# Two context transposes moved across a stage boundary, and the last eviction given to VectorE

## The edit

The two PSUM banks that `finish_layer0` used as `turn_ps` are now the first of the two score buffers of `attend_layer0`, allocated around both stages. TensorE makes transposes 0 and 1 at the end of `attend_layer0`, behind its last products, once the last scores have been masked. `finish_layer0` starts with the copies of these. In the last unit ScalarE no longer scales: VectorE multiplies and adds in four instructions, one for each of the four query tiles (128x64).

```diff
+EARLY_TURNS = 2
...
+def turn_context(nc, c, context, turn_ps, k):
+
+    to = turn_ps[:, k % 2].rearrange("p (c t q) -> p c t q", c=FC, t=2)
+    for fc in range(FC):
+        for t in range(2):
+            mm = nc.tensor.transpose(to[:, fc, t, :], context[:, 2 * k + t, fc * P:(fc + 1) * P], c.ident[:])
+    return mm
...
-        s_ps = [ps(f"s_ps{i}", [P, KT, QG], F32) for i in range(S_RING)]
+        s_ps = [turn_ps] + [ps(f"s_ps{i}", [P, KT, QG], F32) for i in range(1, S_RING)]
...
+            pe.wait_ge(masked, UNITS)
+            for k in range(EARLY_TURNS):
+                turn_context(nc, c, context, turn_ps, k).then_inc(turned, 1)
+            pe.wait_ge(turned, EARLY_TURNS)
+
...
             def scale(u):
-                if u % NCH not in BY_SCALAR:
+                if u % NCH not in BY_SCALAR or u == UNITS - 1:
                     return
...
-                if j in BY_SCALAR:
+                if j in BY_SCALAR and u != UNITS - 1:
                     dve.wait_ge(scaled, scaled_count(u))
                     nc.vector.tensor_tensor(to, parts, to, ALU.add).then_inc(evicted, 1)
                     return
...
-        turn_ps = [ps(f"turn_ps{i}", [P, FC, 2, P], F32) for i in range(2)]
+        turn_ps = [turn_bank[:, i].rearrange("p (c t q) -> p c t q", c=FC, t=2) for i in range(2)]
...
-            turn(0)
             for k in range(CHUNKS - 1):
-                turn(k + 1)
+                if k + 1 >= EARLY_TURNS:
+                    turn(k + 1)
                 project(k)
...
             def copy_context(k):
-                act.wait_ge(turned, k + 1)
+                if k >= EARLY_TURNS:
+                    act.wait_ge(turned, k + 1 - EARLY_TURNS)
```

More of the change, by code:

```diff
@@ L505, in _, with attend_layer0 @@
             dve.wait_ge(v_split, NT // 2)
-def attend_layer0(nc, c, l0, context, staging, x, w, N):
+def turn_context(nc, c, context, turn_ps, k):
[4 more added lines that the diff above has]
+    return mm
+def attend_layer0(nc, c, l0, context, turn_ps, staging, x, w, N):
     NQ, NCH = N // QG, N // CHUNK
@@ L537, in attend_layer0 @@
         evicted = sem("evicted")
+        turned = sem("turned")
         block = ctx.enter_context(nc.Block())
@@ L695, in _, with finish_layer0 @@
                                         ALU.subtract).then_inc(rest_ready, 1)
-def finish_layer0(nc, c, l1, context, staging, N):
+def finish_layer0(nc, c, l1, context, turn_bank, staging, N):
     NT = N // P
@@ L735, in finish_layer0 @@
         v1_ps = [ps(f"v1_ps{i}", [P, 512], F32) for i in range(2)]
-        spread_ps = ([bank[:].rearrange("p c t q -> p (c t q)") for bank in turn_ps]
+        spread_ps = ([turn_bank[:, i] for i in range(2)]
                      + [bank[:].rearrange("p t f -> p (t f)") for bank in o_ps])
@@ L824, in turn @@
             def turn(k):
[L825 to L831, removed]
+                pe.wait_ge(turned_copied, k - 1)
+                turn_context(nc, c, context, turn_bank, k).then_inc(turned, 1)
             def project(k):
@@ L1572, in program @@
             project_layer0(nc, c, l0, tokens, xT, adjT, weights, N)
-            attend_layer0(nc, c, l0, tokens, staging, x, weights, N)
+            turn_banks = ctx.enter_context(ExitStack())
+            turn_ps = turn_banks.enter_context(nc.psum_tensor("turn_ps", [P, KT, QG], F32))
+            attend_layer0(nc, c, l0, tokens, turn_ps, staging, x, weights, N)
         l1 = Layer1(nc, ctx, tokens, N)
-        finish_layer0(nc, c, l1, tokens, staging, N)
+        finish_layer0(nc, c, l1, tokens, turn_ps, staging, N)
+        turn_banks.close()
         attend_layer1(nc, c, l1, staging, src_rows, out, N)
```

## The computation

```python
# layer 0, per batch: N=2048, F=256, H=4, Dh=64, Nc=8 chunks of 256 keys
scores = clip(einsum('bhnd,bhjcd->bhnjc', q, kc) / sqrt(Dh), -10, 10)
scores = where(mask == 0, -10.0, scores)
attn = softmax(scores, axis=-1)                  # within each chunk
ctx = einsum('bhnjc,bhjcd->bhnd', attn, vc)      # summed over chunks
out = layernorm(ctx @ Wo.T + bo + x) * gamma + beta
x = layernorm(x + out)
# layer 1
q = x @ W
e = leaky_relu(e_src[:, :, None] + e_dst[:, None, :]); e = where(adj > 0, e, -9e15)
x = layernorm(x + elu(softmax(e) @ q))
```

## Where the time went without the edit

| | before |
|---|---|
| time, median of 3 runs | 518.84 us (517.35 to 520.83) |
| time of the profiled execution | 520.16 us |
| span of its slowest core, core 1 | 518.4 us |
| TensorE, VectorE, ScalarE, GpSimd busy | 91%, 86%, 82%, 55% of the span |
| mean granted TensorE clock, core 1 | 0.965 |

### One profiled run, no edit

How to read it: one execution, slowest core, us unless ns; L and a number is a source line. 1 busy time by engine, 2 the same in 40 slices (tenths; PEclk the granted TensorE clock), 3 DMA queues, 4 the chain that set the end, 5 groups by cost and what they waited for, 6 DMA issues and landing times. The chain is left out here.

```text
span 518.4 us, 18824 instructions; the slowest of 8 cores (510.2 to 518.4 us)
## 1 busy us (share of the span) xinstructions
PE 472.9 (91%) x8145; PEld 370.8 (72%) x8145; DVE 446.8 (86%) x829; ACT 425.2 (82%) x792; POOL 282.8 (55%) x240
## 2 busy tenths in 40 slices
PE   4998997999999999999999979897788999999990
PEld 1554542777777777777777768666788999999990
DVE  0668997999999999999999957983999899999995
ACT  2575994999999999999999962474999999967935
POOL 1559664999999999999999944740000000000011
PEclk9998997999999999999999989999789899999996
DMA  6999970000000000001700000000202002000004
GB/s 164 313 326 321 338 241 1 1 3 4 1 3 2 3 3 1 3 3 32 201 2 3 3 2 1 0 3 0 86 4 83 4 4 87 4 4 5 4 4 162
DMA packets 13635, 31.46 MB, mean 61 GB/s; under 512 B 2480, under 2 KB 7792, under 8 KB 13168
## 3 DMA queue, kind: packets, MB, share of 16 engines
q1 hardware_dynamic: 12528, 28.15, 17.2%
q0 software_dynamic: 1024, 2.10, 1.3%
HBM read 26.02 MB, written 2.13 MB: 54 GB/s over the span
## 5 line engine op out<-in xcount | busy, mean ns | idle before, releaser
L694 POOL TENSOR_TENSOR attend_rest<-attend_probs 128x1024 f16<-128x1024 f32 (+1 forms) x128 | 210.9, 1680 | 12.6 <-ACT attend_probs L618 12.5
L643 DVE SCALAR_TENSOR_TENSOR attend_probs<-attend_s_ps,layer_clip_mask 128x1024 f32<-128x1024 f32 x128 | 156.5, 1224 | 13.8 <-PE attend_s_ps L577 13.8
L618 ACT ACTIVATE attend_probs<-attend_probs 128x1024 f32<-128x1024 f32 x128 | 144.1, 1126 | 10.9 <-DVE attend_probs L643 10.8
L577 PE MATMUL attend_s_ps<-staging_memory,layer_k_parts 128*128 128x512 f16 x512 | 133.3, 385 | 4.5 <-PEq L163 3.8
L627 ACT ACTIVATE attend_o_ps<-attend_o_ps,attend_inverse 128x64 f32<-128x64 f32 x448 | 106.2, 351 | 0.2 <-DVE attend_inverse L650 0.2
L602 PE MATMUL attend_o_ps<-layer_v_split,attend_probs 128*128 128x64 f16 x896 | 95.4, 195 | 0.0
L601 PE MATMUL attend_o_ps<-layer_v_split,attend_probs 128*128 128x65 f16 x896 | 95.1, 192 | 0.0
L604 PE MATMUL attend_o_ps<-layer_v_split,attend_rest 128*128 128x65 f16 x896 | 94.8, 191 | 0.0
L601 PEld LDWEIGHTS attend_o_ps<-layer_v_split,attend_probs 128*128 128x128 bf16 x896 | 87.3, 101 | 7.2
L602 PEld LDWEIGHTS attend_o_ps<-layer_v_split,attend_probs 128*128 128x128 bf16 x896 | 83.2, 97 | 7.2
L604 PEld LDWEIGHTS attend_o_ps<-layer_v_split,attend_rest 128*128 128x128 f16 x896 | 83.5, 99 | 0.0
(11 more groups left out here) (139 smaller groups left out, 869.7 us busy)
## 6 DMA issues: line engine op xcount, KB each, us to landing
project_adj_in<-adjT SPq DMA_DIRECT2D x32, 512.0 KB, 8.0
project_xT_in<-xT SPq DMA_DIRECT2D x4, 512.0 KB, 8.0
layer_k_parts<-project_k_split POOLq DMA_DIRECT2D x32, 64.0 KB, 6.0
staging_memory<-in_x SPq DMA_DIRECT2D x4, 512.0 KB, 9.7
attend_src_row<-src_rows SPq DMA_DIRECT2D x2, 1024.0 KB, 4.9
out<-staging_memory SPq DMA_DIRECT2D x4, 512.0 KB, 3.0
layer_src_row<-src_rows SPq DMA_DIRECT2D x1, 1024.0 KB, 7.0
project_wq_in<-in_Wq SPq DMA_DIRECT2D x1, 258.0 KB, 12.3
```

What stands on the lines that cost most here:

```text
L577: mm = nc.tensor.matmul(s_ps[u % S_RING][:, kt, :], l0.k_parts[:, h, keys], l0.q_parts[:, g, h, part], start=part == 0, stop=part == 1)
L618: nc.scalar.activation(probs[u % P_RING][:], probs[u % P_RING][:], ACT.Exp, bias=EXP_BIAS, scale=SCALE).then_inc(probs_ready, 1)
L643: nc.vector.scalar_tensor_tensor(out=probs[u % P_RING][:], in0=s_ps[u % S_RING][:], scalar=-RAW_CLIP, in1=l0.clip_mask[:, KT * j:KT * (j + ...
L694: nc.gpsimd.tensor_tensor(rest[u % P_RING][:, :, start:], words[:, :, start:], halves[:, :, 2 * start + 1::2], ALU.subtract).then_inc(rest ...
```

## Timing with the edit

New time over old: 0.9971, so close to no change.

The changed kernel takes 518.07 us (median of 22 runs) beside 519.08 us for the kernel before on the same chip (also 22). The ratio is 0.9971, with a 95% interval of 0.9958 to 0.9984: 0.8 to 2.2 us faster, most likely 1.5. In some executions of any kernel one die is slowed by some per cent; these are left out of every ratio and mean here, and so are two cores of such a die in one experiment's profile.

The account below looks back on a forecast made before the run. The prediction took a chain of latencies to bound the boundary: about 0.8 us gained there plus 0.3 us counted for the clock, so 1.1 us less than 518.84, 517.7 us, with a range of 515.8 to 519.5.

Parts of the forecast that it names:

- The handover: At the boundary into `finish_layer0`, transposes leave the path between block start and first copy: about 0.8 us gained.
- ScalarE's wait: At the same boundary, a wait of ScalarE falls away, perhaps 0.1 us more beside the 0.67 us of transposes.
- The last eviction: In the last unit, VectorE's four 128x64 operations, at most 0.21 us each, end at about 305.6 us as before: no gain.
- the transposes fit into TensorE's idle time: Eight transposes, 1.06 us, fit behind the last product inside 2.47 us of idle time and end before VectorE does.
- an earlier projection carries through to the end: VectorE waits 2.49 us for TensorE before its first residual add, so an earlier first projection should shorten the whole kernel.
- The way to the other side: Four operations take 0.42 us each, block opens 0.85 us later, clock's fall lasts as long or longer: about 519.3 us.
- The clock: After the boundary, the fall to 1.2 GHz shrinks or goes: one to two microseconds, chance one in three, counted 0.3 us.

## Review

### Why the prediction was right, and what it leaves open

The forecast was a gain of 1.1 us, so no change by 1%; 1.0 us in the medians and 0.8 to 2.2 us by the ratio were measured. The main cause shows in the traces of all cores: the first projection of `finish_layer0` starts 3.24 us after the last product of `attend_layer0`, and not 3.84 to 3.88 (4.16 on one core). That is 0.62 us on most cores. What the times show beyond it is not shown to be the clock's.

- **The handover, forecast at 0.8 us (0.67 for the transposes and 0.1 for ScalarE's wait), was 0.62.** ScalarE starts its copy with the block's opening instead of 0.67 us after it. With the transposes made early but the old eviction kept, the first projection started after 3.16 us instead of 3.86: 0.70 us, so the wait brought 0.03 us and not 0.1. The new eviction took 0.07 us back, because the block opens later by as much. With that eviction alone, in an otherwise unchanged kernel, this delay appeared by itself (2.54 us of waiting instead of 2.47).
- **The last eviction, forecast to gain nothing and to end at the same moment, cost 0.07 us.** The four operations of 128x64 took 0.86 us together, beside an estimate of at most 0.84, and VectorE ended 2.00 us after the last product instead of 1.92. Taking ScalarE off the last unit brought nothing, since four small operations last as long as a wait of 0.40 us and an addition of 0.42.
- **That the transposes fit into TensorE's idle time** held: they end 0.91 us after the last product, 1.09 us before VectorE. But the idle time left behind them was forecast at about 1.9 us and was 2.33, since they ended 0.2 us earlier than forecast and the first projection came later than forecast.
- **That an earlier projection carries through to the end** held. On cores with a whole fall of the clock, from the last product to the end of VectorE's work in `finish_layer0`, 56.03 us are left of 56.65, 0.62 less.
- **The way to the other side**, with operations of 0.42 us each, did not come: they took 0.86 us for all four.
- **The clock is the step that stays open.** The forecast gave one chance in three that the fall of TensorE's clock to 1.2 GHz, behind its idle time at this boundary, shrinks or goes away, and counted 0.3 us. A fall costs up to 1.67 us, inside the one to two microseconds that were estimated. But it is not one event for the whole chip: it comes or stays away core by core. In the profiles it came on seven of eight cores before and on 13 of 16 with the change, one core in 16 fewer, which by itself is 0.1 us. The mean time from the last product to the end of VectorE's work in `finish_layer0` fell from 56.28 us to 55.72 over these cores, by 0.56 us in all. The times give more: 1.5 us by the ratio, and 1.13 us by the span averaged over all cores and executions, with a standard error of 0.34. So some 0.5 to 0.9 us beyond the chain are not accounted for. They may be falls that stayed away in the executions without a profile, but no run shows it, and this mean span moves by some tenths without such a reason: with VectorE's eviction alone it fell by 0.42 us, though the traces show no gain at the boundary.
- **The mean granted clock does not settle it.** It was 0.9730 over 25 executions of the changed kernel and 0.9702 before. In the profiles 0.0017 of such a difference of 0.0028 comes from a lower clock in the first 36.72 us after `finish_layer0`, which seven of eight cores had before and six of 16 after, and which cost no time: every core took 36.71 to 36.75 us for them.

What the clock can give is shown. With the change and repeated transposes that keep TensorE busy at the boundary, the clock fell on no core and the mean span was 1.91 us below the kernel before, 1.3 more than the chain's 0.62. With the repeated transposes but without the handover it was 1.70 us below.

The Trainium skill, "TensorE: Matmul & The Clock Gate", Part 1: The HAM clock gate, says that the gate looks at activity in a window that runs freely and does not start with the kernel. The trace agrees as far as it goes: the same instructions with the same idle times lost 1.67 us on one core and nothing on its neighbour. The same part of the Trainium skill says that the throttled state is the default and that activity releases it. That fits a clock that stays up on all eight cores when TensorE is given repeated transposes to do.

### What to carry to other kernels

Where a stage opens with work whose inputs are long there, do it behind the last work of the stage before and hand the PSUM bank over: one transpose group of 0.67 us left the chain here, and 0.62 us of it arrived at the end. Look at the granted clock just after such a boundary, on all cores, before counting the chain alone: idle time of TensorE of 2.3 to 2.5 us before dense matmuls was followed by a fall on most cores, worth more (1.67 us) than the chain, and filling it with repeated transposes stopped the fall on all. Do not read the worth of it from the mean granted clock of the whole span: here a part of its change came from a stage that took 36.72 us at either clock. An effect of this size is lost in a median of the slowest core; the time between two events within each core's trace, taken on every core, shows it to 0.01 us.

### What the runs showed of the hardware that was not expected

- The clock fell after two idle stretches of 2.47 and 0.33 us with 1.06 us of transposes between them on seven cores of eight, after one of 2.33 us on 13 of 16, after one of 2.26 us on five of eight, after 1.62 and 0.33 us on three of six, and on none of 16 when the longest stretch was 0.76 or 0.77 us.
- A fall can cost less than its whole price: on two cores of the kernel before the end of `finish_layer0` came 56.20 us after the last product, where it was 56.6 on four others with a fall (56.3 on one more) and 54.96 without one. On the two the clock fell 2.6 and 2.9 us after the last product, on the four 3.8 to 4.2.
- In the 36.72 us after the last operation of `finish_layer0`, where TensorE was busy for 30.74 us and ScalarE for 36.15, a granted clock of 0.86 instead of 0.91 cost nothing.
- Four reads of PSUM with multiplication and addition, 128x64 each, took 0.86 us together, 0.2 us each, where one plain addition of 128x256 took 0.42.
